# Inverting a chunk's triangular matrix in a delta-rule mixer: 4x4 blocks and repeated squaring in place of doubling block by block

**Profile.** One profiled execution on the slowest core, in us unless ns is written; L12 is line 12 of the kernel. 1 busy time (PEld: TensorE's weight loads), 2 busy tenths in 40 slices (PEclk: granted clock), 3 DMA queues, 4 the chain that ended last, 5 costly groups with the idle time before them and its releaser, 6 DMA issues. The chain is left out here.

```text
span 2732.4 us, 75024 instructions
## 1 busy us (share of the span) xinstructions
PE 2334.4 (85%) x32656; PEld 1569.4 (57%) x32656; DVE 1682.4 (62%) x3984; ACT 1051.1 (38%) x1924; POOL 1108.9 (41%) x979
## 2 busy tenths in 40 slices
PE   1899999999999999999998799997566666768698
PEld 0566666666666666666665466664355555523365
DVE  2576667667667666766765355554655562178577
ACT  3334334334433433433442234333232331356465
POOL 2145545444454554544445310101755361177111
PEclk9999999999999999999999799998666775789799
DMA  3000000000000001000000000000000000200000
GB/s 144 2 2 2 2 2 2 1 2 2 2 2 2 2 2 39 10 2 2 2 2 1 1 1 1 1 1 0 3 4 4 5 4 5 87 1 0 1 16 16
DMA packets 13813, 25.66 MB, mean 9 GB/s; under 512 B 2224, under 2 KB 10800, under 8 KB 12720
## 3 DMA queue, kind: packets, MB, share of 16 engines
q1 hardware_dynamic: 13488, 20.87, 2.1%
HBM read 18.77 MB, written 2.10 MB: 8 GB/s over the span
## 5 line engine op out<-in xcount | busy, mean ns | idle before, releaser
L768 DVE TENSOR_TENSOR enc_sm<-enc_b_sc,enc_cm 128x2048 f32<-128x2048 f32 x192 | 440.0, 2292 | 271.1 <-PE enc_b_sc L448 270.7
L678 ACT ACTIVATE enc_hid<-enc_b_b,wts_cols 128x512 f32<-128x512 f32 x192 | 131.9, 687 | 293.9 <-PE enc_b_b L578 293.9
L463 PE MATMUL enc_b_o<-enc_sm,enc_vx 128*32 128x128 f32 x6144 | 226.7, 277 | 18.5 <-DVE enc_sm L768 18.4
L463 PEld LDWEIGHTS enc_b_o<-enc_sm,enc_vx 128*32 128x32 f32 x6144 | 160.6, 110 | 108.6 <-issue 106.9
L448 PE MATMUL enc_b_sc<-enc_qx,enc_kf 32*128 32x256 f32 x3072 | 220.0, 400 | 0.0
L589 PE MATMUL enc_b_a<-wts_mats,enc_hid 128*128 128x128 f32 x1536 | 213.5, 282 | 0.0
L589 PEld LDWEIGHTS enc_b_a<-wts_mats,enc_hid 128*128 128x128 f32 x1536 | 188.1, 193 | 41.6 <-issue 26.2
L578 PE MATMUL enc_b_b<-enc_h1T,wts_mats 128*128 128x512 f32 x384 | 206.4, 620 | 2.9 <-ACT enc_h1T L717 1.5
L448 PEld LDWEIGHTS enc_b_sc<-enc_qx,enc_kf 32*128 32x128 f32 x3072 | 138.7, 184 | 91.0 <-issue 86.5
L1208 DVE TENSOR_TENSOR moe_hid<-moe_b_v,moe_act 128x512 f32<-128x512 f32 x128 | 88.4, 691 | 149.3 <-ACT moe_act L1128 149.3
L373 POOL TENSOR_TENSOR enc_ksq<-enc_k 128x512 f32<-128x512 f32 x48 | 49.9, 1040 | 312.5 <-ACT enc_k L692 312.5
(11 more groups left out here) (327 smaller groups left out, 5473.1 us busy)
## 6 DMA issues: line engine op xcount, KB each, us to landing
wts_mats<-in_enc_mats SPq DMA_DIRECT2D x6, 768.0 KB, 10.9
fir_tz<-in_dlt_long SPq DMA_DIRECT2D x4, 1024.0 KB, 8.7
wts_rows<-in_enc_rows SPq DMA_DIRECT2D x6, 448.0 KB, 11.0
top_resid<-in_x SPq DMA_DIRECT2D x8, 256.0 KB, 5.0
wts_mats<-in_moe_up SPq DMA_DIRECT2D x1, 2048.0 KB, 7.7
out_y<-moe_row SPq DMA_DIRECT2D x8, 256.0 KB, 2.3
wts_mats<-in_moe_down SPq DMA_DIRECT2D x1, 1024.0 KB, 9.8
late_up<-in_moe_up SPq DMA_DIRECT2D x1, 576.0 KB, 11.4
```

The lines of the kernel that those rows point to most:

```text
L463: ins = pe.matmul(where[r], vx[:, b, t, 8 * f + 2 * r + par, :], sm[:, t % 2, r, 2 * f + par, :], start=(f == 0 and par == 0), stop=(par = ...
L678: act.activation(hid[:, f, :], b_b[:, :], ACT.Relu, bias=cols[:, layer(it), K_BF1 + f:K_BF1 + f + 1]).then_inc(hid_ready, 1)
L768: dve.tensor_tensor(sm[:, t % 2, :, :, :], b_sc[:, :, :].rearrange("p r (j i) -> p r j i", j=4), cm[:, :].unsqueeze(1).unsqueeze(1).to_bro ...
```

**Old kernel.**

| what | before |
|---|---|
| median of 3 runs | 2734.0 us (2733.82 to 2735.54) |
| the profiled execution, its own time | 2734.17 us |
| its span in the profile | 2732.4 us |
| mean granted TensorE clock over the span | 0.921 |
| granted clock, 1960 to 2260 us | 0.61 to 0.79 in stretches of 30 us |
| busy: PE, PEld, DVE, ACT, POOL | 2334.4, 1569.4, 1682.4, 1051.1, 1108.9 us |
| mixer: first and last coupling product on GpSimd | 1934.60 and 2272.31 us |

**Computes.**

```python
M = jnp.where(strict_lower, jnp.einsum('bhncd,bhnmd->bhncm', kbc, kc), 0.0)   # 32x32 of each chunk and head
T = jax.scipy.linalg.solve_triangular(eye + M, jnp.broadcast_to(eye, M.shape), lower=True, unit_diagonal=True)
u = T @ vc
w = T @ kbc
def step(S, xs):                       # one chunk after the other
    q_i, k_i, u_i, w_i = xs
    attn = jnp.where(incl_lower, q_i @ k_i.swapaxes(-1, -2), 0.0)
    u_adj = u_i - w_i @ S
    out_i = q_i @ S + attn @ u_adj
    S = S + k_i.swapaxes(-1, -2) @ u_adj
    return (S, out_i)
```

**Modification.** The inverse now starts from 4x4 blocks: the same 2x2 start, and one doubling (two products), as before. The remaining coupling of a chunk is taken as one matrix, masked by everything beyond the 4x4 blocks: `far_rows` gives F = inverse of the blocks times that coupling, which is nilpotent with power 8 zero. The inverse is then (I + F^4)(I + F^2)(I - F) times the block inverse. `square_and_apply` multiplies the transposed power by two things at once, itself and the running product, as one matmul of 64 columns; it is done for powers 1 and 2, and `apply_fourth` does the last with 32 columns. So a chunk has six products, four of 32 and two of 64 columns. The evictions of the two wide products are split in halves over two PSUM banks: ScalarE takes the squares of the second half while VectorE applies the first, and then they change places. GpSimd makes three coupling matrices, all for group b. The order of products among the steps of the recurrence is changed too, on all three engines.

```diff
-        couple = s.sb("couple", [P, LEVELS, CH])
+        couple = s.sb("couple", [P, 3, CH])
...
-        CT = s.sb("CT", [P, LEVELS, NQ, CH])
+        CT = s.sb("CT", [P, 3, NQ, CH])
+        GX = s.sb("GX", [P, 2, NQ, CH])
+        Fb = s.sb("Fb", [P, NQ, CH])
...
             def coupling(g, l):
...
                     pool.wait_ge(x1_ready, g)
-                if l and g:
-                    pool.wait_ge(z_done[l], g)
+                if l == 1 and g:
+                    pool.wait_ge(z_done, g)
+                if l == 2 and g:
+                    pool.wait_ge(p1_done, g)
                 if l == 0:
...
-            pool.wait_ge(const_ready, 3)
+            pool.wait_ge(const_ready, 4)
             pool.wait_ge(loaded, 64)
             for j in range(ngroups + 4):
-                g_a, g_b, g_c = j, j - 1, j - 2
-                if valid(g_c):
-                    coupling(g_c, 2)
-                    coupling(g_c, 3)
-                    coupling(g_c, 4)
+                g_a, g_b = j, j - 1
                 if valid(g_b):
...
                     coupling(g_b, 1)
+                    coupling(g_b, 2)
                 if valid(g_a):
...
-            def couple_rows(g, l, q):
+            def couple_rows(g, q):
                 if q == 0:
-                    pe.wait_ge(ct_ready[l], g + 1)
-                    if l == 1:
-                        pe.wait_ge(turned_x, 4 * g + 1)
-                        if g:
-                            pe.wait_ge(z_ready[4], g)
-                    else:
-                        pe.wait_ge(t_ready, 3 * g + l - 1)
+                    pe.wait_ge(ct_ready[1], g + 1)
+                    pe.wait_ge(turned_x, 2 * g + 1)
+                    if g:
+                        pe.wait_ge(sq4_ready, 2 * g)
+                        pe.wait_ge(w2_ready, 2 * g)
                 for n in range(NSTEP):
...
                     for h in range(HD):
-                        ins = pe.matmul(b_z[quad(h), c * CH:(c + 1) * CH], CT[quad(h), l, c, :], T[quad(h), g % 2, c, :],
+                        ins = pe.matmul(b_z[quad(h), c * CH:(c + 1) * CH], CT[quad(h), 1, c, :], T[quad(h), g % 2, c, :],
                                         start=True, stop=True)
                 if q == 1:
-                    ins.then_inc(z_done[l], 1)
-
-            def inverse_rows(g, l, q, done):
+                    ins.then_inc(z_done, 1)
+
+            def inverse_rows(g, q):
                 if q == 0:
-                    pe.wait_ge(z_ready[l], g + 1)
-                    pe.wait_ge(turned_x, 4 * g + l)
-                    if l == 1 and g:
-                        pe.wait_ge(t_ready, 3 * g)
+                    pe.wait_ge(z_ready, g + 1)
+                    if g:
+                        pe.wait_ge(xf_ready, g)
                 for n in range(NSTEP):
...
                 if q == 1:
-                    ins.then_inc(done, 1)
-
-            def inverse_columns(g, q):
+                    ins.then_inc(y1_done, 1)
+
+            def far_rows(g, q):
                 if q == 0:
-                    pe.wait_ge(z_ready[4], g + 1)
-                    pe.wait_ge(turned_x, 4 * g + 4)
-                    if valid(g + 2):
-                        pe.wait_ge(pad_k, 2 * g + 6)
-                    elif g:
-                        pe.wait_ge(xf_ready, g)
+                    pe.wait_ge(ct_ready[2], g + 1)
+                    pe.wait_ge(t_ready, g + 1)
                 for n in range(NSTEP):
...
                     for h in range(HD):
-                        ins = pe.matmul(b_x[quad(h), c * CH:(c + 1) * CH], Z[quad(h), c, :], X[quad(h), g % 3, c, :],
+                        ins = pe.matmul(b_z[quad(h), c * CH:(c + 1) * CH], CT[quad(h), 2, c, :], T[quad(h), g % 2, c, :],
                                         start=True, stop=True)
                 if q == 1:
-                    ins.then_inc(x4_done, 1)
+                    ins.then_inc(p1_done, 1)
+
+            def square_and_apply(g, q, power, done):
+                if q == 0 and power == 1:
+                    pe.wait_ge(f_ready, g + 1)
+                    pe.wait_ge(turned_x, 2 * g + 2)
+                    pe.wait_ge(g_ready, g + 1)
+                if q == 0 and power == 2:
+                    pe.wait_ge(sq2_ready, 2 * g + 2)
+                    pe.wait_ge(w1_ready, 2 * g + 2)
+                    pe.wait_ge(f2_ready, g + 1)
+                for n in range(NSTEP):
+                    c = q * NSTEP + n
+                    for h in range(HD):
+                        ins = pe.matmul(b_zy[q][quad(h), 2 * CH * n:2 * CH * (n + 1)], Fb[quad(h), c, :],
+                                        GX[quad(h), :, c, :], start=True, stop=True)
+                ins.then_inc(done, 1)
+
+            def apply_fourth(g, q):
+                if q == 0:
+                    pe.wait_ge(sq4_ready, 2 * g + 2)
+                    pe.wait_ge(w2_ready, 2 * g + 2)
+                    pe.wait_ge(f4_ready, g + 1)
+                for n in range(NSTEP):
+                    c = q * NSTEP + n
+                    for h in range(HD):
+                        ins = pe.matmul(b_y[quad(h), c * CH:(c + 1) * CH], Fb[quad(h), c, :], GX[quad(h), 1, c, :],
+                                        start=True, stop=True)
+                if q == 1:
+                    ins.then_inc(p4_done, 1)
...
                 if in_c:
-                    couple_rows(g_c, 2, 0)
+                    far_rows(g_c, 0)
                 if in_d:
...
                 if in_c:
-                    couple_rows(g_c, 2, 1)
+                    far_rows(g_c, 1)
                 if in_d:
...
                     update(g_d, 1)
-                if in_c:
-                    inverse_rows(g_c, 2, 0, y2_done)
-                if in_d:
-                    key_state(g_d, 2)
-                if in_c:
-                    inverse_rows(g_c, 2, 1, y2_done)
-                if in_d:
-                    solve(g_d, 2)
                 if in_b:
...
-
-                if in_d:
-                    update(g_d, 2)
+                if in_d:
+                    key_state(g_d, 2)
                 if in_b:
...
                 if in_d:
+                    solve(g_d, 2)
+                    for m in range(0, 2):
+                        attend(g_d, m)
+
+                if in_d:
+                    update(g_d, 2)
+                if in_c:
+                    square_and_apply(g_c, 0, 1, p2_done)
+                if in_d:
                     key_state(g_d, 3)
                 if in_c:
-                    couple_rows(g_c, 3, 0)
+                    square_and_apply(g_c, 1, 1, p2_done)
                 if in_d:
                     solve(g_d, 3)
-                if in_c:
-                    couple_rows(g_c, 3, 1)
-
-                if in_d:
-                    update(g_d, 3)
-                    for m in range(4):
-                        attend(g_d, m)
                 if in_a:
                     keys(g_a)
-                if in_d:
+
+                if in_d:
+                    update(g_d, 3)
+                    for m in range(2, 4):
+                        attend(g_d, m)
                     key_state(g_d, 4)
-                if in_c:
-                    inverse_rows(g_c, 3, 0, y3_done)
-                if in_d:
                     solve(g_d, 4)
-                if in_c:
-                    inverse_rows(g_c, 3, 1, y3_done)
-
-                if in_d:
-                    update(g_d, 4)
                 if in_a:
...
+
+                if in_d:
+                    update(g_d, 4)
+                if in_c:
+                    square_and_apply(g_c, 0, 2, p3_done)
                 if in_d:
...
                 if in_c:
-                    couple_rows(g_c, 4, 0)
+                    square_and_apply(g_c, 1, 2, p3_done)
                 if in_d:
                     solve(g_d, 5)
-                if in_c:
-                    couple_rows(g_c, 4, 1)
-
-                if in_d:
-                    update(g_d, 5)
                 if in_a:
...
+
+                if in_d:
+                    update(g_d, 5)
+                if in_b:
+                    couple_rows(g_b, 0)
                 if in_d:
                     key_state(g_d, 6)
+                if in_b:
+                    couple_rows(g_b, 1)
+                if in_d:
+                    solve(g_d, 6)
+                    for m in range(4, 6):
+                        attend(g_d, m)
+
+                if in_d:
+                    update(g_d, 6)
                 if in_c:
-                    inverse_columns(g_c, 0)
-                if in_d:
-                    solve(g_d, 6)
+                    apply_fourth(g_c, 0)
+                if in_d:
+                    key_state(g_d, 7)
                 if in_c:
-                    inverse_columns(g_c, 1)
-
-                if in_d:
-                    update(g_d, 6)
-                if in_b:
-                    couple_rows(g_b, 1, 0)
-                if in_d:
-                    key_state(g_d, 7)
-                if in_b:
```

(153 more changed lines are left out.)

**Effect.** Change in run time: -0.59%.

| what | before | after |
|---|---|---|
| median, runs of the comparison | 2735.07 us | 2719.6 us |
| lowest and highest | 2731.09 to 2737.2 us | 2708.8 to 2724.93 us |
| ratio, 95% interval | | 0.9941 [0.9923, 0.9959] |
| profiled execution, its span | 2734.17, 2732.4 us | 2721.55, 2719.7 us |
| MATMUL instructions of the program | 32656 | 30608 |

The changed kernel is 0.6% faster, some 16 us. The page shows what went: 2048 MATMUL and as many LDWEIGHTS, and 16 packets of instructions. That is 4096 instructions, or 256 to a packet.

A forecast was written before the change was run, and what follows sets the result against it. TensorE's instruction stream was taken to bound the mixer. 2.4 + 3.6 + 0.5 - 2.3 - 2.2 = 2.0 us per iteration, 16 over eight, 2 at the ends: 2734 - 18 = 2716 us, 2688 to 2734 for 8 in 10.

The forecast's parts named there:

- That the instruction stream sets the pace, and two products are worth 6.0 us per iteration: Mixer: TensorE's instruction stream sets the pace; two products fewer save a 2.4 us stop and 3.6 us of runs per iteration.
- one stop per 256 MATMUL: TensorE in the mixer: stops for issue of 2.34 and 2.45 us, about one per 256 MATMUL with their weight loads.
- Wide products cost 2.3 us per iteration: Two products become 64 columns wide: four wide runs add at most 3.1 us, nearer 2.3 where the clock is high.
- GpSimd's coupling at the head is worth 0.5 us because the norm ends the head anyway: Iteration's head: the 2.4 us wait for GpSimd's coupling goes, but VectorE waits there for the norm, so 0.5 us is gained.
- A new wait of 2 us where the first coupling product was moved ahead of VectorE's first columns: First coupling product, one step earlier: waits 2 us while VectorE does halves, a transpose, two convolution steps and first columns.
- The exchange of halves between ScalarE and VectorE costs 0.2 us: Split evictions of the wide products: ScalarE and VectorE exchanging halves adds 0.2 us per iteration.
- 2.0 us in each of eight iterations and 2 us at the ends: Sum over the mixer: 2.0 us saved per iteration, 16 us over eight, and some 2 us at the pipeline's ends.

**Why the prediction came out right in its total, and where its steps missed.**

The main cause of the gain is the number of TensorE instructions. In the mixer TensorE is held up by its own instruction stream: it can stop at each 256 instructions (128 MATMUL and their weight loads), for up to 3.0 us, and from one stop's end to the next go 3.3 to 4.1 us, whatever the small products in between are (3.75 in the kernel before, 4.1 in the changed one, 3.3 and 3.5 where it issued products twice, 3.84 with part of them on 4 columns). The change takes 512 instructions from each of eight groups (4096 in all, 16 instruction packets of 260). With two products issued twice in the changed kernel, so that the number of instructions was as before and everything else as after, the time rose from 0.9941 to 1.0105 of the kernel before, 45 us. With one doubling left out of the kernel before it fell by 41 us; that takes the same number of instructions out of the old order, and with them two evictions, a transpose and a coupling matrix, whose share was not separated. The measured gain of 16 us is what was left after the new order and the wider products had given back most of it.

Point by point:

- **That the instruction stream sets the pace, and two products are worth 6.0 us per iteration (2.4 for a stop, 3.6 for the products).** Right, slightly large: 5.1 us when they are left out of the old order, 5.6 us when they are put back into the new one. The split is not as counted, with one stop per 256 MATMUL. A stop can come at every 128, and the stretch of 254 MATMUL behind that count held one such place that did not show, as wide projections stood in its blocks. So the change takes two blocks out of each iteration, not one, and the stops at them need not be as long as 2.4 us. Most of the price hangs on the instructions, not on the columns: repeats on 4 columns instead of 32 still cost 72% of the full repeats, 32 us. The Trainium skill ("TensorE: Matmul & The Clock Gate", Back-to-back issue gap) gives one issue floor for all widths from 1 to 64 columns. Between 4 and 32 columns these runs agree that the width is the smaller part of the price (28% of it); from 32 to 64 they do not, as 64 matmuls took 1.15 us at 32 columns and 1.93 us at 64, at a granted clock of about 0.5. The 25 ns that it gives are above the 14 ns from start to start measured here, where the matmuls go to four quadrants.
- **Wide products cost 2.3 us per iteration.** This term was mis-sized. With both wide products cut to 32 columns the kernel gained 0.23%, about 6 us or 0.8 us per iteration. The step took the difference of two rows of the timeline, 1.93 against 1.15 us for 64 matmuls. Both were read at a granted clock of about 0.5; at 1.00 the second half of a wide product took 1.07 us in the changed kernel, and 59 narrow matmuls took 0.69 us in the kernel before. And the step took TensorE's busy time for the kernel's time: at 64 columns TensorE was 12.3 us longer busy with the wide products (7.5 and 4.8 us for the two halves), and the stops for issue were 7.2 us shorter (76.6 against 83.8 us, both between 1900 and 2400 us).
- **GpSimd's coupling at the head is worth 0.5 us because the norm ends the head anyway.** The direction held, the size was low: making the couplings early in the kernel before gained 8 us, 1.0 us per iteration, of the 2.4 us of waits in the trace. Part of the rest turned into a wait for VectorE's residual, as assumed: 2.9 us more between 2000 and 2220 us, some 0.6 us per iteration.
- **A new wait of 2 us where the first coupling product was moved ahead of VectorE's first columns.** Right in place, and with the order of the two products around it the largest thing given back. The trace after has this wait with 2.6 us in an iteration of 48.6 us, and it is missing in one of 44.7 us, where a stop of the instruction stream falls on the same place and covers it. With this product one step later, exchanged with the last one, the changed kernel dropped from 0.9941 to 0.9875 of the kernel before, 18 us or 2.3 us per iteration. The exchange also brought the last product of the inverse one step forward and moved one eviction, so the 18 us are those of the order of the two products as a whole; that the wait for the first columns is gone is what the trace shows of it.
- **The exchange of halves between ScalarE and VectorE costs 0.2 us.** It was not run by itself. Where VectorE and ScalarE change places, the trace agrees: TensorE waits 0.17 us for the solution of that step, since a wide projection stands in between. One step on it waits 0.97 us for the residual (at 2158.50 us, and 0.96 us at 2063.72), for which VectorE first did its halves, their transpose and two convolution steps; the sum had no term for that, and what it costs the kernel was not measured.
- **2.0 us in each of eight iterations and 2 us at the ends.** The total came out, 16 us measured against 18, but not the distribution. Two full iterations shortened by 6 us, two by 1.0 and 0.6 us, one grew by 1.8 us, the two before them grew by 2.8 and 2.2 us, and the end of the pipeline shortened by 10 us, where 2 us were expected. The uniform sum was right only as a mean, over iterations in which stop and wait coincide and others in which they add. That the total came so near is in part luck. The terms as measured one by one, 5.1 + 1.0 - 0.8 - 2.3, make 3.0 us per iteration and not 2.0; the width was priced too high and the coupling too low, and something that none of these runs priced took about as much back.

The runs do not close the balance by themselves. From 41 us for the doubling left out go 18 us for the order of the two products and 6 us for width, which leaves 17 us; 16 were measured. But GpSimd's earlier couplings, worth 8 us in the old order, are part of the change too, and with them it would be 25 us. That they are worth little in the new order is argued, not shown: there TensorE waits 16.7 us for the residual between 2000 and 2220 us, against 2.3 before, so the time that they free may end in that wait. What part the other moves in the order have was not separated.

**What to carry to other kernels.**

Where many small matmuls are unrolled and the profile shows TensorE idle for "issue" at even distances of instructions, count instructions, not columns: here making two products twice as wide cost about 0.8 us per iteration, and two products fewer were worth 5 us. Then look at every product that was moved for the engine that makes its operand: exchanging two products, so that one of them stood a step later and behind its operand, gave 18 us. Read several iterations, since a stop of the stream can hide such a wait in one and not in the next.

**What the runs showed of the hardware that was not expected.**

- Blocks of 128 small MATMUL and their weight loads lasted 3.3 to 4.1 us from stop's end to stop's end, whether they held matmuls on 32 columns alone or some on 4. When products were made shorter, the stops grew: by 7.2 us for 12.3 us less of busy time.
- A matmul on 4 columns costs TensorE nearly what one on 32 costs: 31.9 against 33.3 us busy for 1024 of each, each alternating with a full one.
- Width counts at the lower level of TensorE's clock: 64 matmuls on 64 columns took 1.93 us at a granted clock of 0.52 and 1.07 us at 1.00.
- A stop for issue can follow at nearly full length in the block in which TensorE has stood waiting for another engine: after 2.65 us of waiting for VectorE the next stop, less than 128 MATMUL later, was still 1.85 us. The other two long iterations of the same trace show the same (2.99 us and then 2.10, 2.61 and then 1.62). The reason was not looked for.
- The changed kernel's seven times spread over 16 us, the seven of the kernel before over 6 us, and the four with the product one step later over 1.9 us. A cause may be that the stops fall differently against the waits from run to run; this is argued from the two kinds of iteration in one trace, not shown.
